# Summing four token pairs by identity matmuls in PSUM in the last stage of a mixture-of-experts kernel

### What does this kernel compute?

```python
x = x + attention(layernorm(x))          # causal, with its own layer norm and residual inside
h = layernorm(x)
shared = silu_and_mul(h @ shared_gate_up_w.T) @ shared_down_w.T
shared = shared * sigmoid(h @ shared_gate_w.T)
probs = softmax(h @ gate_w.T)
weights, chosen = top_k(probs, 2)        # of 8 experts
for e in range(8):
    w_e = where(chosen == e, weights, 0).sum(-1)
    combined += w_e[:, None] * (silu_and_mul(h @ w13[e].T) @ w2[e].T)
out = x + shared + combined
```

### What does the change do?

The sums of pairs 9, 11, 13 and 15 move to TensorE: a matmul of the float32 identity with the pair's `acc` and two with its expert rows are accumulated in one PSUM bank, and ScalarE copies the bank back to `acc`. GpSimd keeps pairs 10 and 12, VectorE gets pair 14. The new work stands at the end of the programs of TensorE and ScalarE. VectorE does the shared sum of the second late pair with four adds left to do instead of eight.

```diff
-ON_POOL = (10, 12, 14)
+ON_POOL = (10, 12)
+ON_PE = (9, 11, 13, 15)
...
+    def adder(n):
+        pair = ORDER[n]
+        return "pool_added" if pair in ON_POOL else "pe_added" if pair in ON_PE else "dve_added"
     def added(n):
-        on_pool = ORDER[n] in ON_POOL
-        return sum((pair in ON_POOL) == on_pool for pair in ORDER[:n + 1])
+        return sum(adder(m) == adder(n) for m in range(n + 1))
...
             for n, pair in enumerate(ORDER):
-                sp.wait_ge(sem("pool_added" if pair in ON_POOL else "dve_added"), added(n))
+                sp.wait_ge(sem(adder(n)), added(n))
...
+            def sum_parts(n, i):
+                wait(pe, f"parts_loaded{n % PARTS}", (n // PARTS) * 32 + 32)
+                wait(pe, "pe_added", i - 1)
+                dst = banks[6 + i % 2]
+                pe.matmul(dst, identf[:, :], acc[:, ORDER[n], :, :].rearrange("p t d -> p (t d)"),
+                          start=True, stop=False)
+                for k in range(2):
+                    ins = pe.matmul(dst, identf[:, :], cx[:, n % PARTS, k, :], start=False, stop=k == 1)
+                ins.then_inc(sem("pe_summed"), 1)
+            pe.wait_ge(sem("acc_loaded"), 16 * NP)
+            for i, n in enumerate(n for n in range(NP) if ORDER[n] in ON_PE):
+                sum_parts(n, i)
...
+            def copy_sum(n, i):
+                wait(act, "pe_summed", i + 1)
+                act.activation(acc[:, ORDER[n], :, :].rearrange("p t d -> p (t d)"), banks[6 + i % 2], ACT.Copy
+                               ).then_inc(sem("pe_added"), 1)
+            for i, n in enumerate(n for n in range(NP) if ORDER[n] in ON_PE):
+                copy_sum(n, i)
...
-            adds = [(n, k) for n in range(NP) if ORDER[n] not in ON_POOL for k in range(2)]
+            adds = [(n, k) for n in range(NP) if adder(n) == "dve_added" for k in range(2)]
+            n_adds = len(adds)
...
-            late_sum(SOON, 2 * (NP - len(ON_POOL)) - len(adds))
-            while len(adds) > 8:
+            late_sum(SOON, n_adds - len(adds))
+            while len(adds) > 4:
                 add_part(*adds.pop(0))
-            late_sum(NP - 1, 2 * (NP - len(ON_POOL)) - len(adds))
+            late_sum(NP - 1, n_adds - len(adds))
             for n, k in adds:
                 add_part(n, k)
```

### What did one profiled run look like?

The page is one execution under the profiler, slowest core; times in us unless marked ns, Lnnn a source line. Parts: engine busy times, 40 slices in busy tenths (PEclk is TensorE's granted clock), DMA queues, the critical chain, the costliest instruction groups (busy, mean ns, idle before and its releaser), DMA issues. The chain is left out here.

```text
span 645.8 us, 14951 instructions
## 1 busy us (share of the span) xinstructions
PE 566.7 (88%) x4443; PEld 531.2 (82%) x4443; DVE 514.7 (80%) x1731; ACT 295.4 (46%) x707; POOL 307.3 (48%) x431
## 2 busy tenths in 40 slices
PE   5767699979999989999989999967999999999980
PEld 4646689879999879899888999856889999999970
DVE  4768878889787779797888987776878888888797
ACT  2452354553544545445454453433555555555420
POOL 3323343644526446344364454265355555565543
PEclk9678889999999999999998999995999999999986
DMA  5205520220210202102011012133685554553497
GB/s 181 59 30 177 180 79 2 89 67 24 67 33 34 81 9 89 48 21 66 14 53 35 17 52 69 41 105 107 171 265 148 146 159 149 147 162 128 143 386 301
DMA packets 46100, 66.74 MB, mean 103 GB/s; under 512 B 6224, under 2 KB 33360, under 8 KB 45904
## 3 DMA queue, kind: packets, MB, share of 16 engines
q1 hardware_dynamic: 39504, 47.97, 24.6%
q0 software_dynamic: 6528, 17.90, 7.6%
HBM read 36.40 MB, written 30.50 MB: 104 GB/s over the span
## 5 line engine op out<-in xcount | busy, mean ns | idle before, releaser
L235 PE MATMUL bank<-yT,wG 128*128 128x256 f32 x924 | 122.8, 286 | 7.0 <-DVE h L1347 6.5
L235 PEld LDWEIGHTS bank<-yT,wG 128*128 128x128 f32 x924 | 114.2, 191 | 10.4 <-issue 9.7
L1842 POOL DMA_INDIRECT exp_tab<-eo,rows x72 | 71.1, 987 | 30.2 <-issue 26.2
L235 PE MATMUL probsT<-wE,rT 128*128 x432 | 81.1, 323 | 0.0
L1736 POOL DMA_INDIRECT row_tab<-y,di x64 | 62.9, 983 | 17.6 <-issue 17.6
L1722 POOL TENSOR_TENSOR hT<-h,hT 128x256 fp32r<-128x256 f32 x68 | 50.3, 745 | 38.2 <-ACT hT L972 37.7
L235 PEld LDWEIGHTS probsT<-wE,rT 128*128 128x128 f32 x432 | 68.2, 188 | 0.1
L235 PE MATMUL probsT<-wS,hT 128*128 128x256 f32 x420 | 59.1, 295 | 9.6 <-issue 6.9
L235 PEld LDWEIGHTS probsT<-wS,hT 128*128 128x128 f32 x420 | 54.7, 199 | 10.8 <-issue 10.7
L972 ACT ACTIVATE hT<-h 128x256 fp32r<-128x256 f32 x84 | 35.0, 417 | 61.7 <-DVE h L1347 61.6
L1700 POOL TENSOR_TENSOR xT<-xg,xT 128x512 fp32r<-128x512 f32 x16 | 21.3, 1331 | 88.1 <-ACT xT L939 88.1
(11 more groups left out here) (215 smaller groups left out, 1245.2 us busy)
## 6 DMA issues: line engine op xcount, KB each, us to landing
rows<-row_tab SPq DMA_DIRECT2D x72, 129.0 KB, 2.3
cx<-exp_tab SPq DMA_DIRECT2D x32, 256.0 KB, 5.5
x_in<-x SPq DMA_DIRECT2D x16, 256.0 KB, 3.4
xs_tab<-x SPq DMA_DIRECT2D x16, 256.0 KB, 2.2
acc<-xs_tab SPq DMA_DIRECT2D x16, 256.0 KB
out<-acc SPq DMA_DIRECT2D x16, 256.0 KB, 4.0
stage<-w SPq DMA_DIRECT2D x8, 352.0 KB, 3.1
stage<-wgu SPq DMA_DIRECT2D x4, 352.0 KB, 5.5
```

Source lines behind the costliest of these rows:

```text
L235: ins = pe.matmul(dst, lhs(a), rhs(b), start=first and n == 0, stop=last and n == 2)
L1842: pool.indirect_dma_start(out=exp_tab, out_offset=bass.IndirectOffsetOnAxis(ap=rows[:, u, :].bitcast(i32)[:, D:D + 1], axis=0), in_=eo[:, ...
```

### What were the times without the change?

| what | value |
|---|---|
| time, median of 3 runs | 646.62 us |
| the profiled execution's own time | 647.53 us |
| its span in the profile | 645.8 us |
| busy: TensorE, VectorE, ScalarE, GpSimd | 566.7, 514.7, 295.4, 307.3 us |
| last load of expert rows issued | 631.9 us |
| an add of 128x512 on VectorE: shortest, median, longest | 681, 693, 1779 ns |
| an add of 128x512 on GpSimd: shortest, median, longest | 1261, 1524, 1672 ns |

### Faster or slower?

Run time stayed within half a per cent, down by 0.36%.

The changed kernel takes 645.52 us (median of 20 runs, 643.96 to 646.58); the kernel before took 647.41 us in 20 runs beside them (645.96 to 650.72). The ratio is 0.9964, with a 95% interval of 0.9952 to 0.9976: 2.3 us less by the ratio, 1.9 us by the medians. The profiled execution took 646.43 us, with a span of 644.7 us; it lies at the upper end of its 20 runs, so the traces show less of the gain (1.1 us of span) than the times do.

The account below looks back on a forecast made before the run. Transfers bound the kernel to about 638 us, then VectorE's adds; after the change, the last pair's path: 637.3 + 2.9 + 0.6 + 3.24 gives a 644.0 us span, 1.8 us shorter. Forecast time 645.0 us, range 643.2 to 648.2 us.

Parts of the forecast that it names:

- TensorE is free from 629 us on: TensorE before the new sums: its last matmul is done at 628.64 us, and none of the new work can run earlier.
- the last pair's path: End of the changed kernel: load in place near 637.3 us, matmuls 2.9, copy 0.6, store 3.24, span 644.0 us.
- The matmul price: TensorE, last pair: 256 float32 columns average 481 ns, so 512 about 0.96 us and three matmuls 2.9 us, an estimate.
- VectorE sets the end of the kernel before: Stretch after 638 us: VectorE's last eight adds run 7.89 us from 634.67 to 642.56 us, after the transfers' limit.
- 3.24 us for the last store: End of the kernel before: the last store takes 3.24 us, from VectorE's end at 642.56 us to 645.8 us.
- the change takes six adds out of this: VectorE's tail after the transfers: six of its adds go, and the last pair goes over TensorE and ScalarE.
- the chain of its last pair: End of the changed kernel: load, three matmuls, copy and store of the last pair give a span of 644.0 us.
- The forecast's way to a slower kernel: TensorE at half clock: 5.8 us per pair, four queue to 652.2 us, time about 657 us; chance of slower 0.11.

### Why was the prediction right, and what it left out?

The main cause: the program ends 0.2 to 0.3 us after the later of two things, the confirmation of the last store and the end of GpSimd's closing drain (so in all eleven traces), and the change moved both, the stores from 645.6 to 644.4 us and GpSimd's drain from 644.8 to 641.9 us. That GpSimd's end counts is shown by an add of two columns put at the end of GpSimd's program of the changed kernel: it alone took the ratio from 0.9964 to 1.0023. The sums on TensorE were needed: with the third pair moved off GpSimd to VectorE and nothing given to TensorE the ratio was 1.0010 (0.9994 to 1.0026). That the relief of GpSimd was needed as well is less firmly measured: with the four sums on TensorE and the third pair left on GpSimd the ratio was 0.9986 (0.9966 to 1.0005), an interval that still overlaps the change's a little, and in its trace GpSimd's drain ended 1.1 us after the stores. Lighter work on VectorE alone gained nothing: with GpSimd's three pairs left and four of VectorE's adds cut to one column the kernel took 0.9999 of the time before, though its stores were done 1.4 us sooner, counted from the start of VectorE's sum for the first late pair, for GpSimd's drain ended 1.1 us after them.

- That TensorE is free from 629 us on, and that the last pair's path is load, three matmuls, copy, store: right. The terms held: the load in place at 637.7 us (637.3 forecast), matmuls 2.85 us (2.9), copy 0.60 us (0.6), from the copy to the end of the span 3.45 us (3.24). The span of 644.7 us was put at 644.0 us, and the time of 645.52 us at 645.0 us, inside the range of 643.2 to 648.2 us.
- The matmul price was an estimate from one of 256 columns (481 ns), which makes 0.96 us of 512. That three came to 2.85 us where 2.9 us was forecast is partly luck: in steady work a matmul began every 0.86 us (two pairs 2.57 us apart, at 629.18 and 631.75 us), while in the last pair, after a wait, the second began 0.96 us after the first. The Trainium skill (FP8 and Floating Point Precision, TensorE Precision Notes) says that true float32 takes four passes through the array; the trace agrees in the time of 0.86 us for 512 columns, as two instructions of 0.43 us: four times 512 cycles at 2.4 GHz are 0.853 us.
- That VectorE sets the end of the kernel before, plus 3.24 us for the last store, and that the change takes six adds out of this: true but incomplete. Four of the six stood among its last eight adds, the other two before them. Those 3.24 us were four stores, issued between 641.19 and 642.59 us, since SyncE takes the pairs in a fixed order and pairs 14 and 1, already summed, stood behind pair 13. Storing them as they became ready, with no work moved, made the kernel 0.16% faster (0.9984, interval 0.9971 to 0.9996). In the changed kernel the stores of pairs 13, 14 and 1 are issued at 638.1 to 638.9 us, and only the last pair's is left.
- That the end of the changed kernel is the chain of its last pair: nearly. Summing that pair on VectorE brought its sum forward by 2.5 us and gained nothing (0.9972 against 0.9964), since the stores were still draining at 398 GB/s until 640 us; leaving out 1.3 MB of them as well took the ratio to 0.9940.
- GpSimd had no part in the forecast: that its end does not matter was not argued, only left out. GpSimd's last add ended four microseconds before VectorE's, and the page puts GpSimd at 48% busy; its drain of 6.3 us beyond the last add is not counted as busy. That the measured time lies so near the forecast is luck in this respect: the change happened to take a pair from GpSimd as well. With that pair left there the gain was 0.9 us by the ratio of 0.9986, where 1.6 us had been forecast.
- The forecast's way to a slower kernel was a halved clock of TensorE. It did not come: the three earlier pairs kept TensorE at work, and the clock stayed at 1.00. With only the last pair on TensorE it came: after 8.6 us of idling the clock was 0.50 and the first matmul took 2.05 us instead of 1.12 us.

What stays open: with the third pair moved from GpSimd to VectorE and nothing on TensorE, the one trace ends as early as the changed kernel's, while the median of 12 runs is no better than before; the traced run is among the faster half of them. Why GpSimd's drain lasts as long as it does no run shows. And how the 2.3 us divide between the stores' better order and VectorE's lighter work was not separated; reordering alone reached GpSimd's drain at 1.0 us.

### What carries over to other kernels?

Before moving work off the engine that ends last, look for the second-latest end, and include what the busy times leave out: the closing drain of each engine and the confirmation of the last store. Give GpSimd its work early and let it stop early; here its last operation has to end 6.3 us before the stores are done. Where one queue stores results in a fixed order, put the results in the order in which they become ready; here this gave 0.16% with no work moved.

### What did the runs show of the hardware?

- GpSimd's closing drain lasted 7.6 to 8.0 us from the start of a last add of 512 columns, in ten traces, and 6.54 us from the start of an add of two columns: in all eleven it ended 6.3 us after that add's end. VectorE's closing drain was 0.70 us from the start of its last add, in the kernels before and after.
- An add of VectorE took 0.69 us alone and 1.56 to 1.78 us beside adds of GpSimd, which themselves took 1.3 to 1.7 us (the kernels before and after). The Trainium skill (SBUF — State Buffer, Who interferes with whom) has VectorE instructions with two inputs from SBUF contend with GpSimd instructions that read it, since the second input comes through a shared read interface; the trace agrees in that two of VectorE's adds took 3.23 us while GpSimd made its two, and two took 1.49 us after it was done.
- Loads and stores together ran at 390 to 409 GB/s in windows of 2 us, from 622 to 636 us in the kernel before and to 640 us in the kernel after, and the DMA share then read 1.05 to 1.07.
